# A graph kernel: layer norm sums moved to ScalarE, single offset loads, other product parts, and half of a search's additions on GpSimd

**Trace summary.** One profiled execution on the slowest core, in us unless ns is written; L12 is line 12 of the kernel. 1 busy time (PEld: TensorE's weight loads), 2 busy tenths in 40 slices (PEclk: granted clock), 3 DMA queues, 4 the chain that ended last, 5 costly groups with the idle time before them and its releaser, 6 DMA issues.

```text
span 2164.2 us, 20266 instructions
## 1 busy us (share of the span) xinstructions
PE 2023.1 (93%) x7007; PEld 1169.1 (54%) x7007; DVE 822.0 (38%) x1570; ACT 564.8 (26%) x1039; POOL 818.5 (38%) x844
## 2 busy tenths in 40 slices
PE   6688999989999999999999999989989899999994
PEld 2366666644544544455544455458964354556673
DVE  8857777785011320000220000265430424535554
ACT  0164454410000240000330000442022533535451
POOL 0277777777777777777773000000000000000000
PEclk8899999999999999999999999989999999999998
DMA  8036668884454224444225444058820000000000
GB/s 268 11 115 214 211 232 301 311 327 155 150 149 149 89 61 149 152 153 156 74 74 146 149 152 150 0 198 277 316 76 0 0 0 8 5 8 10 8 9 14
DMA packets 108728, 271.90 MB, mean 126 GB/s; under 512 B 45775, under 2 KB 72990, under 8 KB 103251
## 3 DMA queue, kind: packets, MB, share of 16 engines
q1 hardware_dynamic: 67778, 189.79, 27.2%
q10 hardware_dynamic: 14224, 80.33, 9.8%
q0 software_dynamic: 26624, 0.48, 0.9%
HBM read 186.81 MB, written 83.70 MB: 125 GB/s over the span
## 4 chain that ended last, share of the span: by engine, by line
PE 90%; DVE 4%; issue 2%; ACT 2%; DMA 2%; SPq 0%; ACTq 0%; DVEq 0%
PE bank L1473 37%; PE bank L1561 16%; PE bank L1512 6%; PE bank L1441 6%; PE bank L1364 5%; PE bank L1350 4%; PE bank L1549 4%; PE bank L1582 4%; PE bank L1346 2%; PE bank L1271 2%; PE bank L1336 1%; PE bank L1312 1%; PE bank L1421 1%; DMA chunk<-in_edge_attr 1%; DMA ring<-C_d 1%
## 5 line engine op out<-in xcount | busy, mean ns | idle before, releaser
L1473 PE MATMUL bank<-ring,h_nm 128*128 128x512 f32 (+2 forms) x2100 | 798.7, 539 | 3.5 <-PE bank L1473 1.5
L1473 PEld LDWEIGHTS bank<-ring,h_nm 128*128 128x128 f32 x2100 | 394.7, 190 | 372.5 <-issue 199.4
L460 POOL DMA_INDIRECT A_d<-wS,idxA x416 | 417.7, 1004 | 214.6 <-issue 124.7
L460 POOL DMA_INDIRECT C_d<-cnt,idxC x416 | 398.3, 958 | 126.9 <-issue 126.5
L1561 PE MATMUL bank<-za,w 128*128 128x512 f32 (+2 forms) x896 | 341.2, 543 | 12.2 <-ACT za L1217 12.2
L1561 PEld LDWEIGHTS bank<-za,w 128*128 128x128 f32 x896 | 171.3, 192 | 180.1 <-issue 133.1
L646 DVE SCALAR_TENSOR_TENSOR emb<-bank,emb 128x512 fp32r<-128x512 f32 x208 | 133.9, 685 | 79.6 <-ACT emb L1078 58.4
L778 DVE BATCH_NORM_STATS2 bst<-HT 128x6 f32<-128x512 f32 (+2 forms) x42 | 26.3, 626 | 329.0 <-ACT HT L1118 329.0
L1155 ACT COPY PT<-bank 128x512 f32<-128x512 f32 (+2 forms) x28 | 14.9, 531 | 509.6 <-PE bank L1473 509.6
L1364 PE MATMUL bank<-emb,hot 128*128 128x512 f32 x416 | 124.9, 422 | 23.9 <-issue 23.1
L1078 ACT ACTIVATE emb<-bank 128x512 fp32r<-128x512 f32 x208 | 113.1, 596 | 108.2 <-PE bank L1350 108.2
(11 more groups left out here) (188 smaller groups left out, 1892.0 us busy)
## 6 DMA issues: line engine op xcount, KB each, us to landing
ring<-A_d SPq DMA_DIRECT2D x75, 795.0 KB, 4.3
ring<-A_d SPq DMA_DIRECT2D x75, 768.0 KB, 4.3
C_d<-zt ACTq DMA_DIRECT2D x25, 1564.0 KB
ring<-C_d SPq DMA_DIRECT2D x25, 795.0 KB, 4.3
ring<-C_d SPq DMA_DIRECT2D x25, 768.0 KB, 4.1
chunk<-in_edge_attr SPq DMA_DIRECT2D x103, 128.0 KB
A_d<-wS,idxA POOLq DMA_INDIRECT x416
C_d<-cnt,idxC POOLq DMA_INDIRECT x416, 2.6
```

The costliest lines, as they stand in the source:

```text
L460: pool.indirect_dma_start(dram[:, :], bass.IndirectOffsetOnAxis(ap=idx[:, j:j + 1], axis=0), values[:, j:j + 1], None).then_inc(S[f"{name} ...
L1473: ins = pe.matmul(bank[q][:, 0:w], h_nm[:, k, m * P:m * P + P], ring[:, n_ % NSLOT, at:at + w], start=opens, stop=closes)
```

**Timings so far.**

- time before, median of 3 runs: 2168.49 us (2166.54 to 2172.27)
- the profiled execution's own time: 2165.95 us
- its span in the profile: 2164.2 us
- TensorE busy: 2023.1 us, 93%
- VectorE busy: 822.0 us, 38%
- ScalarE busy: 564.8 us, 26%
- GpSimd busy: 818.5 us, 38%
- search: from the first comparison to the tables' transposes: 11.5 to 83.8 us
- first layer norm and its map: 87.6 to 129 us
- edge stage: about 133 to 461.9 us
- first product with A: 461.9 to 729.7 us

**Reference program.**

```python
h = jnp.maximum(_layernorm(x), 0.0)                  # x: 3125 x 256
h = h @ W_in + b_in
for l in range(3):                                   # 53125 edges, sorted by dst
    msgs = edge_weight[:, None] * h[dst]             # row = src, col = dst
    pooled = segment_sum(msgs, src, 3125) + h
    hid = relu(batch_norm(pooled @ W1[l] + b1[l]))
    h = relu(batch_norm(hid @ W2[l] + b2[l]))
x = x + h
h = jnp.maximum(_layernorm(x), 0.0)
# second network: the same edges and a self loop per node
e = relu(edge_attr @ ee_w1 + ee_b1) @ ee_w2 + ee_b2  # 53125 x 64 -> 256
agg = segment_sum(h[src] + e, dst, 3125)
# three dense layers (1024 wide) with layer norms follow, and x + relu(...)
```

**Change tried.**

- In the search, the products of every second distance (odd `i`) go to a new tile `ewP`; GpSimd adds them up in `totP`, and VectorE adds `totP` to the total once. TensorE adds up the others.
- ScalarE takes the sums of x and of its squared deviations (two activations with an accumulator for each of 25 blocks) in place of VectorE's statistics; VectorE's last two small steps of the norm run inside the search's last distance.
- TensorE turns the first two blocks of normalised x ahead of the search's tables, and the map uses banks 2, 3, 6 and 7.
- The presetting of `S_T` (`own_edges`) moves from the head of the edge stage: half of it to ScalarE's time after its sums, half between the blocks of the map.
- In the edge loop each offset is loaded by itself, just before the pair of groups that needs it.
- The first product's parts are 13, 9 and 3 blocks.

```diff
-        PARTS = ((0, 13), (13, 20), (20, NB))
+        PARTS = ((0, 13), (13, 22), (22, NB))
...
+            c(pool.memset(totP[:, :], 0.0))
+            for i in range(1, last + 1, 2):
+                pool.wait_ge(S["dd"], steps["ew", i])
+                if i > 1:
+                    pool.wait_ge(S["pa"], i // 2)
+                pool.tensor_tensor(totP[:, :], totP[:, :], ewP[:, i // 2 % 2, :], ALU.add).then_inc(S["pa"], 1)
...
+            def norm_vectors():
+
+                dve.wait_ge(S["ln_sd"], 1)
+                c(dve.reciprocal(rs[:, :], sd[:, :]))
+                dve.scalar_tensor_tensor(nb[:, :], mu[:, :], -1.0, rs[:, :], ALU.mult, ALU.mult).then_inc(S["ln_nb"], 1)
...
-                if i >= 2:
-                    dve.wait_ge(S["pd"], 2 * i - 2)
-                dve.tensor_tensor(ewD[:, i % 2, :], eqD[:, i % 3, SEG:HW - SEG].bitcast(F32), wH[:, SEG + d:HW - SEG + d],
+                if i >= 4 and i % 2 == 0:
+                    dve.wait_ge(S["pd"], sums_ew[i - 4])
+                elif i >= 4:
+                    dve.wait_ge(S["pa"], i // 2 - 1)
+                dve.tensor_tensor((ewD, ewP)[i % 2][:, i // 2 % 2, :], eqD[:, i % 3, SEG:HW - SEG].bitcast(F32), wH[:, SEG + d:HW - SEG + d],
                                   ALU.mult).then_inc(S["dd"], 1)
...
-            dve.wait_ge(S["pd"], 2 * last + 2)
+            dve.wait_ge(S["pa"], (last + 1) // 2)
+            c(dve.tensor_tensor(totD[:, :], totD[:, :], totP[:, :], ALU.add))
+            dve.wait_ge(S["pd"], sums_ew[last])
...
-            dve.wait_ge(S["x_in"], 32)
-            for b in range(NB):
-                dve.bn_stats(st[:, b, :], x_nm[:, b, :]).then_inc(S["ln_var"], 1)
-            dve.wait_ge(S["ln_var"], NB)
-            for b in range(NB):
-                dve.bn_aggr(mv[:, b, :], st[:, b, :]).then_inc(S["ln_var"], 1)
...
-                def offsets(i):
+                def offset(u):
                     if isinstance(ps_, int):
                         return nc.values_load_multi_w_load_instructions(
-                            blkoff[0:1, ds(i * 4, 4)], engines=[mybir.EngineType.DVE], min_val=0, max_val=WIN)[1]
+                            blkoff[0:1, ds(u, 1)], engines=[mybir.EngineType.DVE], min_val=0, max_val=WIN)[1][0]
...
-                    before = None if head else offsets(i - 1)[3]
-                    offs = offsets(i)
                     for q in range(8):
+                        u = i * 4 + q // 2 - 1
+                        if q % 2 and not (head and q < 2):
+                            off = offset(u)
                         low_parts(i * 8 + q, q % 2)
...
+            for b in range(NB):
+                act.activation(h_nm[:, b, :], x_nm[:, b, :], ACT.Copy, scale=1.0 / D,
+                               accum_out=mu[:, b:b + 1]).then_inc(S["ln_var"], 1)
+            act.wait_ge(S["ln_var"], NB)
+            for b in range(NB):
+                act.activation(h_nm[:, b, :], x_nm[:, b, :], ACT.Square, scale=-1.0,
+                               bias=mu[:, b:b + 1], accum_out=ssq[:, b:b + 1]).then_inc(S["ln_var"], 1)
...
+            own_edges(1, 0, LDA)
+            own_edges(1, LDA, NP - LDA)
...
+                if b in (4, 8, 12, 16):
+                    act.wait_ge(S["turnA"], 1)
+                    own_edges(0, (b // 4 - 1) * 800, 800)
...
-                    pe.wait_ge(S["dd"], steps["ew", i])
-                    pe.matmul(bank[1][0:NR, 0:RE], ident[0:NR, 0:NR], ewD[:, i % 2, :], start=i == 0, stop=i == last
-                              ).then_inc(S["pd"], 1)
+                    if i % 2 == 0:
+                        pe.wait_ge(S["dd"], steps["ew", i])
+                        pe.matmul(bank[1][0:NR, 0:RE], ident[0:NR, 0:NR], ewD[:, i // 2 % 2, :], start=i == 0, stop=i == last
+                                  ).then_inc(S["pd"], 1)
...
             for b in range(NB + 1):
+                if b == 2:
+                    pe.wait_ge(S["dup_done"], 1)
+                    turn_tables(4, tbl, totD, "turnA")
```

More of the change, by code:

```diff
@@ L133, in build @@
         totD = put("totD", [NR, RE], st_at + 10752)
-        part = put("part", [RP, 2, SC], st_at)
         h_at = region(NB * D * 4)
@@ L147, in build @@
         eqC = put("eqC", [NR, 2, RE], pt_at + 23104)
+        ewP = put("ewP", [NR, 2, RE], pt_at + 23104)
+        totP = put("totP", [NR, RE], pt_at + 30528)
+        part = put("part", [RP, 2, SC], pt_at + 27200)
         w2 = put("w2", [P, KH, HID], pt_at)
@@ L249, in build @@
         mv = own("mv", [P, NB, 2])
+        mu = own("mu", [P, NB])
+        ssq = own("ssq", [P, NB])
         sd = own("sd", [P, NB])
@@ L270, in build @@
         bank = [ps(f"bank{i}", [P, 512]) for i in range(8)]
-        names = """consts pd g_clear win_in b1_in first_done q_clear q_in x_in s_in w_in vec_in b_in fl0 fl1 fl2 fl3 fl4 fillC flag_done dd pair_in dup_done turnA tabA turnC tabC g_in idx_done s_init dc tables_out
+        names = """consts pd pa g_clear win_in b1_in first_done q_clear q_in x_in s_in w_in vec_in b_in fl0 fl1 fl2 fl3 fl4 fillC flag_done dd pair_in dup_done turnA tabA turnC tabC g_in idx_done s_init dc tables_out
             q_ready q_turned rel_ready rel_next brute_in brute_done key_out dve_c
@@ L326, in build @@
             steps["ew", i] = 2 * i + 3 if i < last else 2 * i + 2
+        sums_eq = [i + 1 + (i + 1) // 2 for i in range(last + 1)]
+        sums_ew = [i + 1 + i // 2 + 1 for i in range(last + 1)]
         @block.sync
@@ L571, in take_flag @@
                                   ).then_inc(S["flag_done"], 1)
-            between = {6: check_order, 10: windows, 13: take_flag}
+            def norm_vectors():
+                dve.wait_ge(S["ln_sd"], 1)
+                c(dve.reciprocal(rs[:, :], sd[:, :]))
+                dve.scalar_tensor_tensor(nb[:, :], mu[:, :], -1.0, rs[:, :], ALU.mult, ALU.mult).then_inc(S["ln_nb"], 1)
+            between = {6: check_order, 10: windows, 13: take_flag, last: norm_vectors}
             def compare(i):
@@ L579, in compare @@
                     dve.wait_ge(S["dd"], steps["ew", i - 3])
-                    dve.wait_ge(S["pd"], 2 * i - 5)
+                    dve.wait_ge(S["pd"], sums_eq[i - 3])
                 d = near[i]
@@ L616, in _ @@
             c(dve.scalar_tensor_tensor(keyC[:, :], sH[:, inner], float(LDA), dH[:, inner], ALU.mult, ALU.add))
-            dve.wait_ge(S["x_in"], 32)
-            for b in range(NB):
-                dve.bn_stats(st[:, b, :], x_nm[:, b, :]).then_inc(S["ln_var"], 1)
-            dve.wait_ge(S["ln_var"], NB)
-            for b in range(NB):
-                dve.bn_aggr(mv[:, b, :], st[:, b, :]).then_inc(S["ln_var"], 1)
-            dve.wait_ge(S["ln_sd"], 1)
-            c(dve.reciprocal(rs[:, :], sd[:, :]))
-            dve.scalar_tensor_tensor(nb[:, :], mv[:, :, 0], -1.0, rs[:, :], ALU.mult, ALU.mult).then_inc(S["ln_nb"], 1)
             dve.wait_ge(S["win_in"], 32)
@@ L631, in _ @@
                 dve.wait_ge(S["w_mm"], b + 1)
-                dve.tensor_tensor(h_nm[:, b, :], bank[2 + b % 2][:, 0:D], b_in[:, :], ALU.add).then_inc(S["win_done"], 1)
+                dve.tensor_tensor(h_nm[:, b, :], bank[6 + b % 2][:, 0:D], b_in[:, :], ALU.add).then_inc(S["win_done"], 1)
             def edges(ps_):
-                dve.wait_ge(S["s_init"], 1 + 2 * DH)
+                dve.wait_ge(S["s_init"], 7)
                 def one_hots(g, slot):
@@ L666, in add @@
                                       ALU.add).then_inc(S["e_add"], 1)
-                def offsets(i):
+                def offset(u):
                     if isinstance(ps_, int):
                         return nc.values_load_multi_w_load_instructions(
-                            blkoff[0:1, ds(i * 4, 4)], engines=[mybir.EngineType.DVE], min_val=0, max_val=WIN)[1]
-                    return [ps_ * P] * 4
+                            blkoff[0:1, ds(u, 1)], engines=[mybir.EngineType.DVE], min_val=0, max_val=WIN)[1][0]
+                    return ps_ * P
                 def body(i, head, tail):
-                    before = None if head else offsets(i - 1)[3]
-                    offs = offsets(i)
                     for q in range(8):
+                        u = i * 4 + q // 2 - 1
+                        if q % 2 and not (head and q < 2):
+                            off = offset(u)
                         low_parts(i * 8 + q, q % 2)
@@ L683, in body @@
                             continue
-                        u = i * 4 + q // 2 - 1
                         if q % 2 == 0:
@@ L687, in body @@
                         else:
-                            add(u, (q // 2 + 1) % 2, offs[q // 2 - 1] if q > 1 else before)
-                    return offs
+                            add(u, (q // 2 + 1) % 2, off)
                 one_hots(0, 0)
@@ L694, in edges @@
                     body(i, False, False)
-                offs = body(NGR // 8 - 1, False, True)
+                body(NGR // 8 - 1, False, True)
                 pair_sum(NG2 - 1, (NG2 - 1) % 2)
```

(31 more changed lines are left out.)

**Outcome.** Faster: a run takes 0.68% less time than it did.

The changed kernel takes 2154.29 us (median of 6 runs, 2152.70 to 2156.62) against 2167.51 us before (6 runs, 2164.26 to 2177.46): a ratio of 0.9932, 95% interval 0.9911 to 0.9954. It is 13.2 us faster.

What follows compares the result with a forecast made beforehand. Up to the first product it saw one chain: VectorE's search, norm and map, TensorE-bound edge stage. 2168.5 + 10 - 15 - 10 + 2 = 2155.5 us; predicted 2155, range 2134 to 2172 us.

Steps and rivals of the forecast that it cites:

- +10 us in the search: Search: VectorE loses 0.6 us for each of 19 GpSimd additions, 12 us, by memory contention; net 10 us slower.
- -15 for the norm and the preset: Norm and map: statistics, early norm and first turned blocks save about 13 us; presetting S_T elsewhere brings 15 in all.
- -10 in the edge stage: Edge loop: single offset loads fit partly into VectorE's slack, regaining 10 of the 23.1 us TensorE lost in 13 stretches.
- +2 for the DMA queues: End of edge stage: clears already load the DMA queues, so a faster stage gives 2 us back.
- 0 in the first product: First product: parts of 13, 9 and 3 blocks change nothing.
- the prediction's own other side: GpSimd additions over 1 us block VectorE, 20 us and more; single loads cost as before; about 2176 us; slower: 0.13.
- the scatters end near 625 us: First product: scatters into A would end near 625 us, before the last three blocks are wanted, so they delay nothing.

**Why the time was right, and three of its steps were not.**

The prediction said 2155 us; measured were 2154.29. Its direction and its main places hold, but the match is luck in good part. Forecast were +10 us in the search, -15 for the norm and the preset, -10 in the edge stage, +2 for the DMA queues and 0 in the first product; measured were about +15.5, -17.4, -27.5, +3.0 and +13.1. The single errors are up to 17.5 us, and together they come to 0.3 us.

**The main cause: VectorE's register loads no longer stop TensorE.** In the edge stage VectorE loaded its column offsets at the head of each turn of its loop, and TensorE lost 23.1 us in 13 stretches there. (The prediction counted five offsets; the code has two loads of four at that place and uses five of the eight values.) With single loads between VectorE's operations it loses nothing at the turns. With this as the only change to the kernel before, it takes 2140.4 us (ratio 0.9884); the changed kernel with the loads back at the head takes 2166.0 us (ratio 1.0007), no gain at all. The prediction counted 10 us, since it supposed that a load would fit only "partly" into VectorE's slack of 0.8 us a pair of groups. This is the term that was mis-sized most: the stage's wait fell by all of 23.1 us. TensorE's busy time in the stage fell too, from 296.0 to 291.6 us for the same matmuls; before, its granted clock was 0.83 in two slices of 10 us in the middle of the stage (187 to 197 and 357 to 367), and after it was 1.00 from 144 to 414 us. How much of the 4.4 us is the clock is not worked out. Fewer values in each load would not have done it: four single loads in a row at the head of a turn left VectorE a gap of 2.85 us at one turn, where two loads of four had left 2.50, and TensorE waits of 24.2 us over the stage; the kernel took 2170.1 us.

**The search got slower by more than forecast.** The prediction said 10 us, from 0.6 us lost for each of 19 GpSimd additions; it was 15.5 us. Each of the 19 additions held one VectorE operation: 16 products of 0.69 us took 1.76, and three other operations lost 2.2 us together. That makes 19.4 us, or 1.02 us an addition, against 3.7 us that VectorE no longer waited for TensorE. The mechanism, two engines in each other's way at the memory, was right and the size was not; here the prediction's own other side, additions of over 1 us that block VectorE for some 20 us, came true. With GpSimd's sum given back to TensorE the kernel took 2138.8 us, 15.5 us less. With GpSimd writing 19 memsets in place of the additions, the products stayed at 687 ns. By the Trainium skill ("SBUF — State Buffer", section "Who interferes with whom") a VectorE instruction with two SBUF inputs contends with a GpSimd instruction that reads SBUF, and not with one that only writes. The traces agree on both halves: 1.76 us for a product that met an addition, 687 ns beside memsets, with the reserve that these memsets were also shorter, 0.52 us. The same section exempts VectorE instructions with at most one SBUF input, outside the 2-port performance modes. The one VectorE operation here with a single 104x512 input that met GpSimd was held: 1.53 us beside an addition and 0.76 beside a memset, where it took 0.49 in the kernel before. Whether it ran in such a mode no trace here shows.

**The norm was nearly right.** Said were 13 us for the statistics and the early blocks, and 2 for the preset of `S_T`, 15 in all. Measured from the transposes of the search's tables to the end of the map it is 15.0 us (45.3 to 30.3), and TensorE's wait for ScalarE at the head of the edge stage, where the preset was exposed, fell by another 2.4 us (3.0 to 0.6). No run takes these parts of the change out one by one. The gain up to the map's end only cancels the search's loss: the map ends at 129.6 us, where it ended at 129.1.

**The parts of 13, 9 and 3 did not "change nothing".** This step failed. The argument was that the scatters end near 625 us, before the last three blocks are wanted. The last scatter into A began at 652.5 us (634.9 in the kernel before, so 625 was too early), and TensorE still did not need the last three blocks before 684 us. The block that came too early was another one. Two things were left out. The scatters begin only after the search, so they shifted by the same 15 us, from 87.3 to 102.9 us. And a part of nine blocks asks for its ninth block, block 21, in its first half: the part began near 577 us, and the wait for block 21 began at 618.3 us. A part of seven stops at block 19 and first does the second half of the columns, so that block 21 is asked for only after some 7 times 10.6 = 74 us, past 651 us. The scatter that block 21 needed landed at 621.5 us and its load at 626.8 us; TensorE sat idle for 8.5 us, and the next 12 matmuls took 8.2 us, 0.68 us each at a granted clock of 0.66, where 43 just before had taken 0.43 each at 1.00. The nine blocks took 106.7 us, where 9 at the earlier 10.6 us make 95.3, so 11.4 us were lost, of 13.1 for the whole product. With the parts back at 13, 7 and 5, and nothing else, the wait is gone and the product ends 11.1 us earlier; the whole kernel took 2147.4 us, 6.9 us less. In its profile the stages after the product, which the parts don't touch, took 5 us longer, partly at a lower granted clock. Why is open. The later the search ends, and the earlier the edge stage does, the longer is this wait: with the search given back to TensorE the product began 19.5 us earlier, the scatters 15 us earlier, and the wait was 13.0 us. No run combines the single loads with that search and the parts of 13, 7 and 5.

**The DMA queues took about what was said.** A loss of 2 us was forecast at the end of the edge stage; the wait for edge attributes grew by 3.0 us. That an earlier end of the stage is the reason isn't shown: with the search given back to TensorE the stage ended 19.5 us earlier still, and the wait was 2.7 us, less than the 3.6 us before the change. Why is open.

In one sum, by the stages: +15.5 in the search, -15.0 up to the map's end, -27.1 from there to the end of the edge stage, +13.1 in the first product, is -13.5 us; the rest of the kernel is the same to 0.1 us.

**What to carry to other kernels.**

Spread register loads over a loop's body, one beside each use, when the engine that does them feeds a busier one: bunched at the head of a turn they stalled VectorE for 2.5 to 2.9 us at the turns shown here, and one at a time they cost nothing. Before moving half of an engine's help to GpSimd, ask whether GpSimd will read SBUF while VectorE runs operations with two SBUF inputs; to relieve an engine for which the chain waited 3.7 us can't be worth more than that. And when a stage is made to end earlier, look up the rate of whatever feeds the next stage, and in which order the next stage asks for it.

**What the runs showed of the hardware that was not expected.**

- A GpSimd addition of two 104x512 tiles took 1.64 us on average in the search, a memset of the same tile 0.52 us, VectorE's product of that size 0.69 us when undisturbed.
- The hold goes both ways. The VectorE comparisons, which have two SBUF inputs as well, kept their 0.72 us: each starts before GpSimd's addition, and it is the addition that gets longer, 1.70 us behind a comparison and 1.27 us in the two cases that had none before them (timeline, at 32.38 and 91.62 us). The product behind the comparison is then held until 0.55 us after the addition's end.
- A held operation looks busy and not idle: it shows as a product of 1.76 us, or as a small one (128x25) of 1.14 us that takes 0.19 alone, with no wait before it.
- Single register loads apart from each other cost TensorE nothing visible, with the branch of VectorE's hardware loop still in place. With four of them in a row at the loop's head, VectorE's gap at a turn was 2.85 us.
